# A reordered prologue: zero matmuls in three portions, LoRA tables in five pieces, weight folds and GpSimd work moved

### Which function is being tuned?

```python
# layer 0: pooling by softmax over masked scores, for every row j
scores = tanh(x @ W1 + b1) @ v
p = softmax(where(mask[type], scores[:, None, :], -1e30))
x = x + (p @ x) / mask.sum(-1)
# layer 1: a matrix per sequence
x = x + x @ W[cat] + b[cat]
# layer 2: feed-forward with a common and an expert LoRA (ALPHA = 2, rank 16 each)
h = relu(x @ wi.T + 2 * (x @ cwi_a.T) @ cwi_b.T + 2 * (x @ ewi_a[e].T) @ ewi_b[e].T)
x = x + h @ wo.T + 2 * (h @ cwo_a.T) @ cwo_b.T + 2 * (h @ ewo_a[e].T) @ ewo_b[e].T
# layer 3: reaction and diffusion on the (tokens, features) grid, reflected at the edges
x = x + zX * lap_x(x) + zY * lap_y(x) + zR * x * (1 - x)
```

### What was edited?

- TensorE: the first zero matmuls are 16, not 18. The twelve ahead of the logits become three, then five behind the first scan (`srow_step` 1), then six behind the second (`srow_step` 2).
- TensorE: folds 0 and 1 go from between the pooling blocks to behind the third projection; folds 2 and 3 and `score(2)` from behind layer 1 to behind the first hidden block of step 0.
- VectorE: `counts_by_block` goes ahead of `spread_in(0)`; the first LoRA correction is split around `finish_x1(0, 1)`, behind the first pair of x1; `add_w` of folds 2 and 3 goes into step 0 and `reaction` to its end.
- LoRA: the rounding and the correction of the tables run in five pieces instead of four (the wo part of `la` in two halves), for every sequence.
- GpSimd: `split_h(0)` waits for the first row maxima, and `split_h(1)` comes ahead of the remainders of folds 2 and 3.
- In step 1 `spread_coef(1)`, `spread_e` and `spread_in(1)` come ahead of the last two pieces of the weights.

```diff
-        LORA = [(slice(0, D), slice(0, F)), (slice(D, D + F), slice(F, F + D))]
+        LORA = [[("la", slice(0, D)), ("lb", slice(0, F))],
+                [("lb", slice(F, F + D)), ("la", slice(D, D + F // 2))],
+                [("la", slice(D + F // 2, D + F))]]
+        NLORA = 5
+
+        def lora_count(n, g):
+
+            return NLORA * n + 2 * g
...
                 if i in (0, 2):
-                    pe.wait_ge(s["lora_done"], 4 * n + i + 2)
+                    pe.wait_ge(s["lora_done"], lora_count(n, i // 2) + 2)
+                elif i == 6:
+                    pe.wait_ge(s["lora_done"], lora_count(n, 2) + 1)
...
             pe.wait_ge(s["warm_zero"], 1)
-            keep_warm(18)
+            keep_warm(16)
             pe.wait_ge(s["ld_w1"], 16)
             project(0)
             keep_warm(3)
             score_rows(0)
             score(0)
-            keep_warm(12)
+            keep_warm(3)
+            pe.wait_ge(s["srow_step"], 1)
+            keep_warm(5)
+            pe.wait_ge(s["srow_step"], 2)
+            keep_warm(6)
             logits(0)
...
             pool_block(0, 0)
             pool_block(0, 1)
             score(1)
-            fold(0, FOLDS[0])
             pool_block(0, 2)
             pool_block(0, 3)
-            fold(0, FOLDS[1])
             for j in range(J):
                 turn(0, j)
             project(2)
+            fold(0, FOLDS[0])
+            fold(0, FOLDS[1])
             layer1(0)
-            fold(0, FOLDS[2])
-            fold(0, FOLDS[3])
-            score(2)
             project(3)
 
             def step(b, slot):
                 n = b + 1
                 hidden(b, 0)
                 first = isinstance(b, int) and b == 0
+                if first:
+                    fold(b, FOLDS[2])
+                    fold(b, FOLDS[3])
+                    score(2)
                 hidden(b, 1)
...
             tanh(1)
             split_wc(0)
             round_lora(0, 1)
+            round_lora(0, 2)
+            split_x1(0)
+            tanh(2)
             split_w(0, 0)
-            split_x1(0)
             split_w(0, 1)
-            tanh(2)
             bias_x2(0)
-            split_w(0, 2)
-            split_w(0, 3)
             tanh(3)
...
             block_maxima(0)
+            counts_by_block()
             spread_in(0)
             split_p(0)
             split_carry(0)
             split_coef(0)
-            counts_by_block()
-            split_lora(0, 0)
             finish_x1(0, 0)
             scores_in(1)
+            split_lora(0, 0, (0,))
+            finish_x1(0, 1)
+            split_lora(0, 0, (1,))
+            split_x1(0)
             v.wait_ge(s["ld_wi"], 16)
             add_w(0, 0)
-            finish_x1(0, 1)
             add_w(0, 1)
-            reaction()
-            split_x1(0)
-            split_lora(0, 1)
             split_x2(0, (0,))
+            split_lora(0, 1, (0,))
             split_x2(0, (1,))
-            v.wait_ge(s["ld_wo"], 16)
-            add_w(0, 2)
-            add_w(0, 3)
-            scores_in(2)
+            split_lora(0, 1, (1,))
+            split_lora(0, 2)
...
             pool.wait_ge(s["sel_f_done"], 4)
+            pool.wait_ge(s["rowmax_done"], 1)
             split_h(0)
```

More of the change, by code:

```diff
@@ L251, in load_lora @@
                 expert = sp.value_load(ids[0:1, ds(n + B, 1)], min_val=0, max_val=NEXP - 1)
-                need(sp, s["lora_done"], 4 * n)
+                need(sp, s["lora_done"], NLORA * n)
                 for raw, expert_d in ((la_raw, la_expert_d), (lb_raw, lb_expert_d)):
@@ L728, in round_lora @@
                     act.wait_ge(s["ld_lora"], 2 * 16 * (n + 1))
-                need(act, s["fold_mm"], NFOLD * n - 2 + 2 * g)
-                for i, cols in enumerate(LORA[g]):
-                    part, raw = ((la, la_raw), (lb, lb_raw))[i]
+                need(act, s["fold_mm"], NFOLD * n - (0 if g else 2))
+                for name, cols in LORA[g]:
+                    part, raw, i = (la, la_raw, 0) if name == "la" else (lb, lb_raw, 1)
                     act.activation(part[:, cols], raw[:, cols], ACT.Copy,
@@ L799, in step @@
                 relu_hidden(b, 0)
+                if first:
+                    split_w(b, 2)
+                    split_w(b, 3)
                 if not first and not last:
@@ L810, in step @@
                     relu_hidden(b, 2)
+                if isinstance(b, int) and b == 1:
+                    spread_coef(1)
+                    spread_e(n)
                 split_w(b, 6)
@@ L817, in step @@
                     return
-                if isinstance(b, int) and b == 1:
-                    spread_coef(1)
-                    spread_e(n)
                 if not first:
@@ L830, in step @@
                 relu_hidden(b, 4)
+                round_lora(n, 2)
                 split_w(n, 0)
@@ L1010, in finish_x1, with split_lora @@
                                            op1=ALU.add).then_inc(s["x1_done"], 1)
[L1012 to L1016, removed]
+            def split_lora(n, g, places=(0, 1)):
+                for at, (name, cols) in enumerate(LORA[g]):
+                    if at not in places:
+                        continue
+                    part, raw, i = (la, la_raw, 0) if name == "la" else (lb, lb_raw, 1)
+                    v.wait_ge(s["lora_hi_done"], lora_count(n, g) + at + 1)
                     v.scalar_tensor_tensor(out=part[:, cols], in0=raw[:, cols], scalar=cf[:, CF_LO + i:CF_LO + i + 1],
@@ L1137, in step @@
                 second = isinstance(b, int) and b == 1
+                split_hidden(b, 0)
                 if first:
+                    v.wait_ge(s["ld_wo"], 16)
+                    add_w(b, 2)
+                    add_w(b, 3)
+                    scores_in(2)
                     fill_rows(m3)
-                split_hidden(b, 0)
                 if not first and not last:
@@ L1148, in step @@
                     split_lora(n, 0)
+                if second:
+                    spread_in(1)
                 add_w(b, 6)
@@ L1162, in step @@
                     scan_before(1)
-                if second:
-                    spread_in(1)
                 split_hidden(b, 2)
@@ L1180, in step @@
                 add_w(n, 3)
+                split_lora(n, 2)
                 if first:
@@ L1201, in step @@
                 finish_x3(b)
+                if first:
+                    reaction()
             step(0)
@@ L1286, in _ @@
             split_wc(0)
-            for i in range(4):
+            for i in range(2):
                 split_w(0, i)
             split_h(1)
+            for i in range(2, 4):
+                split_w(0, i)
             selectors()
```

### What does the profiler show before the change?

One profiled execution on the slowest core, in us unless ns is written; L12 is line 12 of the kernel. 1 busy time (PEld: TensorE's weight loads), 2 busy tenths in 40 slices (PEclk: granted clock), 3 DMA queues, 4 the chain that ended last, 5 costly groups with the idle time before them and its releaser, 6 DMA issues.

```text
span 291.9 us, 4999 instructions
## 1 busy us (share of the span) xinstructions
PE 279.8 (96%) x1365; PEld 214.6 (74%) x1365; DVE 228.1 (78%) x357; ACT 171.3 (59%) x300; POOL 190.3 (65%) x159
## 2 busy tenths in 40 slices
PE   7979999999999999999999999999999999999995
PEld 2435567888767877788778878787888878888762
DVE  1757957989969797879798787979797979875565
ACT  2227487755595577665775569366855776455212
POOL 1313365666889945994599639983799459935802
PEclk9978999999999999999999999999999999999999
DMA  7999560060213222151206131603232230012012
GB/s 222 225 297 394 171 145 1 6 157 0 74 36 93 71 94 89 31 133 73 81 29 162 38 108 36 152 10 108 72 89 72 82 98 0 0 75 72 0 72 74
DMA packets 15687, 27.32 MB, mean 94 GB/s; under 512 B 4676, under 2 KB 9284, under 8 KB 15414
## 3 DMA queue, kind: packets, MB, share of 16 engines
q1 hardware_dynamic: 14804, 26.82, 31.8%
q10 hardware_dynamic: 866, 0.29, 0.4%
HBM read 19.23 MB, written 4.19 MB: 80 GB/s over the span
## 4 chain that ended last, share of the span: by engine, by line
PE 78%; DVE 8%; issue 5%; ACT 4%; DMA 3%; ACTq 1%; DVEq 0%
PE rb L334 9%; PE rb L336 9%; PE rb L335 9%; PE ob L334 8%; PE ob L335 8%; PE ob L336 8%; PE xb L334 4%; PE xb L335 4%; PE xb L336 4%; PE tb L491 3%; DMA cb<-cb_dram 3%; PE tb L457 2%; PE tb L486 2%; DVE lb L1017 2%; PE xb L406 1%
## 5 line engine op out<-in xcount | busy, mean ns | idle before, releaser
L1046 DVE SCALAR_TENSOR_TENSOR hid_lo<-rb,hid_hi 128x512 fp32r<-128x512 f32 x64 | 43.9, 685 | 31.3 <-ACT hid_hi L738 30.9
L738 ACT ACTIVATE hid_hi<-rb 128x512 fp32r<-128x512 f32 x64 | 38.0, 594 | 45.2 <-PE rb L336 44.7
L1227 POOL TENSOR_TENSOR wo_lo<-w_sum,wo_hi 128x512 fp32r<-128x512 f32 x32 | 41.0, 1303 | 30.9 <-ACT wo_hi L745 30.9
L1227 POOL TENSOR_TENSOR wi_lo<-w_sum,wi_hi 128x512 fp32r<-128x512 f32 x32 | 42.1, 1338 | 28.6 <-ACT wi_hi L745 28.5
L334 PE MATMUL ob<-hid_hi,wo_hi 128*128 128x512 f32 x128 | 52.0, 406 | 0.4
L334 PE MATMUL rb<-x_hi,wi_hi 128*128 128x512 f32 x128 | 50.9, 398 | 0.0
L335 PE MATMUL ob<-hid_lo,wo_hi 128*128 128x512 f32 x128 | 50.2, 392 | 0.0
L336 PE MATMUL ob<-hid_hi,wo_lo 128*128 128x512 f32 x128 | 50.0, 391 | 0.0
L336 PE MATMUL rb<-x_hi,wi_lo 128*128 128x512 f32 x128 | 49.9, 390 | 0.0
L335 PE MATMUL rb<-x_lo,wi_hi 128*128 128x512 f32 x128 | 49.9, 390 | 0.0
L334 PEld LDWEIGHTS ob<-hid_hi,wo_hi 128*128 128x128 f32 x128 | 24.1, 188 | 6.6 <-issue 2.0
(11 more groups left out here) (169 smaller groups left out, 563.5 us busy)
## 6 DMA issues: line engine op xcount, KB each, us to landing
scratch<-xT_dram SPq DMA_DIRECT2D x8, 512.0 KB, 9.4
xn<-xn_dram SPq DMA_DIRECT2D x8, 512.0 KB, 5.4
out_dram<-scratch SPq DMA_DIRECT2D x7, 512.0 KB, 2.6
x_next<-x SPq DMA_DIRECT2D x14, 224.0 KB, 2.5
la_raw<-la_expert_dram SPq DMA_DIRECT2D x8, 320.0 KB, 4.0
lb_raw<-lb_expert_dram SPq DMA_DIRECT2D x8, 320.0 KB, 4.8
wc_raw<-wc_dram SPq DMA_DIRECT2D x8, 256.0 KB, 2.6
wi<-wi_dram SPq DMA_DIRECT2D x1, 1024.0 KB, 13.4
```

Source lines behind the costliest of these rows:

```text
L738: act.activation(hid_hi[:, k % 2, :], rb[k % 2][:, :], ACT.Relu).then_inc(s["hid_hi_done"], 1)
L1046: v.scalar_tensor_tensor(out=hid_lo[:, k % 2, :], in0=rb[k % 2][:, :], scalar=0.0, in1=hid_hi[:, k % 2, :].bitcast(F32), op0=ALU.max, op1= ...
L1227: pool.tensor_tensor(wfold(FOLDS[i], "lo"), w_sum[:, i % WS, :], wfold(FOLDS[i], "hi").bitcast(F32), ALU.subtract).then_inc(s["w_lo_done"], 1)
```

### How fast was the old version?

| | before |
|---|---|
| median of three runs | 291.16 us |
| the profiled execution's own time | 293.73 us |
| span in the profile | 291.9 us |
| TensorE matmuls busy | 279.8 us (96%) |
| VectorE busy | 228.1 us (78%) |
| ScalarE busy | 171.3 us (59%) |
| GpSimd busy | 190.3 us (65%) |
| mean granted TensorE clock | 0.986 |
| chain that ended last | PE 78%, DVE 8%, issue 5%, ACT 4%, DMA 3% |

### Faster or slower?

Change in run time: +6.5%.

The kernel became slower: 311.1 us median (310.23 to 312.65, four runs) against 291.4 us (290.58 to 291.96, four runs), a ratio of 1.0652 with a 95% interval from 1.0609 to 1.0696. The profiled execution's span is 308.8 us, 16.9 us more than before.

The account below looks back on a forecast made before the run. A serial chain from scans to layer 1 was taken to bound the first 40 us, TensorE afterwards. Of 3.5 us gained not all arrives, as x loads hold the third projection: about 1.9 us off, 289.3 us, between 286.9 and 291.8.

Parts of the forecast that it names:

- The pieces: LoRA tables: the halved pieces only add instructions to VectorE and ScalarE, off the bound; no time was charged for them.
- The reach of the prologue: After the first 40 us TensorE is busy throughout, so what the prologue gains should reach the end.
- The pacing: Zero matmuls behind the two scans: TensorE's 1.86 us idling before the row maxima should fall under 1 us.
- The second projection: Prologue, TensorE: at full clock it takes 1.94 us, as the third does, instead of 2.87.
- pooling began: Prologue: pooling should start 2 to 3 us earlier.
- The first pair of x1: Prologue: it no longer waits behind the 1.28 us LoRA correction, another 0.8 us gained.
- The join of the two scans on VectorE: Prologue: GpSimd's subtraction leaves the window of the 1.50 us join; estimated gain 0.7 us.
- The third projection: Prologue: needs two x loads queued behind wo, so it moves only from 31.2 us to about 29.5.
- The sum: Whole kernel: the terms together take about 1.9 us off.
- The strongest case for slower: TensorE, early, waits for loads or before the first projection; clock halves across layer 1, near 293 us; slower had 0.18.

### Why was the prediction wrong?

The main cause of the measured 311.1 us is a load issued too late in every step of the loop. The change cuts the LoRA tables into five pieces and corrects the fifth late. SyncE's load of the next tables waits for the last piece, and the load of x two sequences ahead stands behind it in SyncE's order. ScalarE, which rounds that x, then waited 21.9 us instead of 1.5, and 20.8 us of it in the loop, where it had not waited before. With the x load put ahead of the table load, and nothing else altered, the changed kernel took 294.66 us and ScalarE waited 0.8 us, none of it in the loop. With a like delay put into the old kernel, and nothing else, it took 307.6 us, beside 292.69 us undelayed. The fifth piece's own work is not the cause: with that piece corrected directly behind the fourth the changed kernel took 294.72 us.

Step by step:

- The pieces. The prediction held that the halved LoRA pieces only add instructions to VectorE and ScalarE, off the bound. This is the step that failed. It looked at what a piece costs (a half takes 0.74 to 1.74 us on VectorE in the loop) and not at who waits for the last one. The table load waits for all pieces, five now; followed through SyncE's list, that wait leads to the x load. Before, the x load was issued 6.15 us ahead of ScalarE's rounding of that x (5.18 us ahead of the work on x1 that precedes it) and needed 5.4 us to land. There was hardly any slack to spend: the change left 0.86 of the 5.18 us.
- The reach of the prologue. The prediction took it that TensorE is busy throughout afterwards, so that what the prologue gains reaches the end. The first hidden block did start 2.6 us earlier (36.92 us), but at the rounding of the next sequence's x1, one step later, 0.1 us of it was left, as folds and a score had only moved and VectorE kept TensorE waiting 0.99 us. With the late load repaired in either way 0.6 to 1.1 us was left there and was gone after the next step. Even that gain was one over an execution whose clock had fallen: the old prologue with the clock at 1.00 (seen in the old kernel with delayed loads) reached that rounding at 61.26 us, the new one at 63.11 and 63.69. So these traces show no gain of the new order at an equal clock, and a forecast of 1.9 us off would have failed without the late load too. A busy TensorE is no proof that the other engines can follow it when it comes earlier.
- The pacing. TensorE's 1.86 us pause ahead of the row maxima did vanish, as forecast. The clock fell all the same, from 1.00 to 0.50 around 20.5 us, behind a new pause of 1.42 us which the prediction did not see. It came from the block counts, moved into the stretch into which GpSimd's subtraction was moved too: 2.71 us instead of 1.03. The second projection took 3.36 us, not the 1.94 forecast, and pooling began 1.3 us earlier (24.16 against 25.48), not 2 to 3. The first pair of x1, freed of the LoRA correction ahead of it, began 0.04 us behind its pooling matmuls instead of 0.57: 0.5 us, not 0.8.
- The join of the two scans on VectorE. The 0.7 us from moving GpSimd's subtraction away from it came: 0.69 us instead of 1.50. The Trainium skill, in "SBUF — State Buffer", section "Who interferes with whom", says that a VectorE instruction with two inputs in SBUF contends with a GpSimd instruction that reads SBUF. The trace agrees on both sides: the join got faster where the subtraction left, and one of the count additions, with two inputs in SBUF, took 1.90 us against 0.23 where it came.
- The third projection. Forecast near 29.5 us, it began at 29.31. In the changed kernel's trace no load held it, because the pooling ahead of it was itself late. With the x load put ahead of the table load, and the clock at 1.00, it began at 28.27 us, after waiting 0.73 us for its load, so the queue of loads does bound it, about 1.2 us earlier than estimated.
- The sum. The 1.9 us do not come out of the terms named: 1.7 us from the third projection, less 0.5 us for the two folds put behind it (0.73 us in the trace), are 1.2 us.
- The strongest case for slower was a second halving of the clock around layer 1, ending near 293 us. It did not happen there: TensorE waited neither for those loads nor ahead of the first projection, and from 28 to 38 us the clock stayed at 1.00. The loss lay in the loop, which neither the sum nor that case had looked at.

### What carries over to other kernels?

When a piece of work is divided or moved, follow every semaphore that its last piece raises to the end of the queue that waits for it: in a list that issues in order, a load that needs nothing of it can stand behind one that does. Put the load with the nearer deadline first, and compare its lead with its landing time before spending it. A repair of one pause should be checked for what the moved work now runs into.

### What did the runs show of the hardware?

- Pauses of different length had different ends. After 1.86 us of idling (old prologue) and 1.42 us (new one) the granted clock fell to 0.50 for some 3 to 7 us, but in the changed kernel with the x load put ahead of the table load the same 1.42 us pause came at 18.14 us, the clock stayed at 1.00, and the second projection took 1.94 us instead of 3.36. With the fifth piece corrected behind the fourth it was the same: a pause of 1.42 us, 1.00 and 1.94 us. So the length of the one pause alone does not decide it in these traces.
- The same old prologue gave first roundings of the next sequence's x1 at 64.25 us in the kernel before and at 61.26 us in the same kernel with its loads delayed in the loop, one execution each. In the faster one GpSimd's subtraction began at 11.58 us instead of 13.25 and left the join alone (0.69 us instead of 1.50); the pause ahead of the maxima was 0.60 us instead of 1.86, and the clock stayed up.
